# Weight quantisation with ScalarE's absolute values in bf16 and a bounded rounding summand in PSUM

## The diff under test

Scales: the block maximum goes to PSUM, is raised to a smallest value, and two bit operations give the scale and its inverse, where the bits of the exponent are flipped. The scaled elements are half of what they were, and the two later factors make up for it. Scales are made two pieces ahead, at the end of the rounding of a piece, with three buffers for the scale. Rounding: ScalarE writes 2^22 times the absolute values as bf16, VectorE bounds them above and below into a PSUM tile of two banks, and this bounded value is the summand that VectorE adds and subtracts. This replaces the masking of the exponent and its bounding and multiplication. ScalarE's copy of a transposed piece into the weights now comes behind the absolute values of the next piece but one in its order. Two small products of the attention move to another PSUM bank.

```diff
 SHRUNK = 2.0 ** 4
+W_GREW = 2.0
 PART_PRODUCTS = ((0, 0), (0, 1), (1, 0))
 TINY = 2.0 ** -120
-ROUND_STEP = 1.5 * 2.0 ** 22
+TO_ROUND = 2.0 ** 22
+LEAST_ROUND = TO_ROUND * 0.5 * (1 + 2.0 ** -6)
+MOST_ROUND = TO_ROUND * 2 * (1 + 2.0 ** -7)
+W_CLIP = 3.0
 SCALED = 2.0 ** 13
...
 
-        ps_rn, ps_z, ps_up, ps_down = bank("ps_rn"), bank("ps_z"), bank("ps_gate_up"), bank("ps_down")
-        ps_gi, ps_base, ps_route, ps_turn = bank("ps_gi"), bank("ps_base"), bank("ps_route"), bank("ps_turn")
+        ps_wide = ctx.enter_context(nc.psum_tensor("ps_rn_turn", [P, 1024], F32))
+        ps_rn, ps_turn = ps_wide[:, 0:512], ps_wide[:, 512:1024]
+        ps_z, ps_up, ps_down = bank("ps_z"), bank("ps_gate_up"), bank("ps_down")
+        ps_gi, ps_base, ps_route = bank("ps_gi"), bank("ps_base"), bank("ps_route")
         ps_gate = ps_up
...
         wy = [gi[:, u * PIECE:(u + 1) * PIECE] for u in range(2)]
-        wm = [gi[:, 2 * PIECE:3 * PIECE], sb("wm1", [P, PIECE])[:, :]]
+        w_abs, w_round = sb("w_abs", [P, PIECE], BF16)[:, :], ps_wide[:, :]
         wqn = [qfT_flat[:, u * PIECE:(u + 1) * PIECE] for u in range(2)]
-        wam, we, wnew, wsc, winv = ([sb(f"{x}{u}", [P, PIECE // MXB]) for u in range(2)]
-                                    for x in ("wam", "we", "wnew", "wsc", "winv"))
+        wam, w_least = ps_gi[:, 0:MXB], ps_gi[:, MXB:2 * MXB]
+        winv = [sb(f"winv{u}", [P, PIECE // MXB]) for u in range(2)]
+        wsc = [sb(f"wsc{u}", [P, PIECE // MXB]) for u in range(3)]
         wih_flat = wih[:, 0:KD, :].rearrange("p k n -> p (k n)")
...
         w_loaded = [sem(f"w_piece_loaded{u}") for u in range(2)]
-        w_kept_sc = sem("w_scale_kept")
-        w_small, w_y, w_m = sem("w_scales"), sem("w_scaled"), sem("w_round")
+        w_small, w_y, w_abs_ok = sem("w_scales"), sem("w_scaled"), sem("w_absolute")
+        w_round_ok, w_added = sem("w_rounding_ready"), sem("w_rounding_added")
         w_q, w_out, w_mm, w_ev = sem("w_rounded"), sem("w_quantised"), sem("w_turned"), sem("w_kept")
...
 
-            def piece(turn, u):
+            def keep_piece(turn, u):
                 ps = (ps_up, ps_z)[u]
                                      ACT.Copy).then_inc(w_ev, 1)
+
+            def absolute(turn, u):
+                act.wait_ge(w_y, count_piece(turn, u, 1))
+                wait(act, w_round_ok, count_piece(turn, u))
+                nc.scalar.activation(w_abs, wy[u], ACT.Abs, scale=TO_ROUND).then_inc(w_abs_ok, 1)
+
+            def piece(turn, u):
+                if (turn, u) == (0, 0):
+                    absolute(0, 0)
+                if (turn, u) != (TURNS - 1, 1):
+                    absolute(turn + u, 1 - u)
+                if (turn, u) != (0, 0):
+                    keep_piece(turn + u - 1, 1 - u)
+                if (turn, u) == (TURNS - 1, 1):
+                    keep_piece(turn, u)
 
...
                     act.wait_ge(at_pe, 4)
-                    nc.scalar.activation(acol[:, :], ps_gi[:, 0:1], ACT.Copy).then_inc(at_act, 1)
+                    nc.scalar.activation(acol[:, :], ps_base[:, 0:1], ACT.Copy).then_inc(at_act, 1)
                 if step != 5:
...
                     wait(act, inter_done, count(f, NF, s // 2))
-                    nc.scalar.activation(gs, ps_gate[:, :], ACT.Silu, scale=SHRUNK).then_inc(gs_done, 1)
+                    nc.scalar.activation(gs, ps_gate[:, :], ACT.Silu, scale=SHRUNK / W_GREW).then_inc(gs_done, 1)
                 for t, n, there in ((f, s // 2 - 2, F and s in (4, 6)), (e, s // 2 + 2, E and s in (0, 2))):
...
                 dve.wait_ge(w_loaded[u], (turn + 1) * 16)
-                v.tensor_reduce(wam[u][:, :], blocked(wst[u][:, :]), AX_X, ALU.max,
+                v.tensor_reduce(wam, blocked(wst[u][:, :]), AX_X, ALU.max,
                                 apply_absolute_value=True).then_inc(w_small, 1)
                 dve.wait_ge(w_small, k + 1)
-                v.tensor_scalar(we[u][:, :].bitcast(U32), wam[u][:, :].bitcast(U32), EXP_MASK, None,
+                v.tensor_scalar(w_least, wam, TINY, None, ALU.max).then_inc(w_small, 1)
+                dve.wait_ge(w_small, k + 2)
+                v.tensor_scalar(winv[u][:, :].bitcast(U32), w_least.bitcast(U32), EXP_MASK, EXP_MASK,
+                                ALU.bitwise_and, ALU.bitwise_xor).then_inc(w_small, 1)
+                wait(dve, w_out, count_piece(turn, u, -2))
+                v.tensor_scalar(wsc[count_piece(turn, u) % 3][:, :].bitcast(U32), w_least.bitcast(U32), EXP_MASK, None,
                                 ALU.bitwise_and).then_inc(w_small, 1)
-                dve.wait_ge(w_small, k + 2)
-                wait(dve, w_kept_sc, count_piece(turn, u, -1))
-                v.tensor_scalar(wnew[u][:, :], we[u][:, :], TINY, 0.25, ALU.max, ALU.mult).then_inc(w_small, 1)
-                dve.wait_ge(w_small, k + 3)
-                v.reciprocal(winv[u][:, :], wnew[u][:, :]).then_inc(w_small, 1)
 
 
-                if not (turn == TURNS - 1 and u == 1):
-                    scales(turn + u, 1 - u)
-                k = count_piece(turn, u) * 3
-                wait(dve, w_out, count_piece(turn, u, -1))
-                v.tensor_copy(wsc[u][:, :], wnew[u][:, :]).then_inc(w_kept_sc, 1)
-                dve.wait_ge(w_y, count_piece(turn, u, 1))
-                v.tensor_scalar(wm[u].bitcast(U32), wy[u].bitcast(U32), EXP_MASK, None,
-                                ALU.bitwise_and).then_inc(w_m, 1)
-                dve.wait_ge(w_m, k + 1)
-                v.tensor_scalar(wm[u], wm[u], 1.0, ROUND_STEP, ALU.max, ALU.mult).then_inc(w_m, 1)
-                dve.wait_ge(w_m, k + 2)
-
-                v.scalar_tensor_tensor(wy[u], wy[u], -6.0, wm[u], ALU.max, ALU.add).then_inc(w_m, 1)
-                dve.wait_ge(w_m, k + 3)
-                v.scalar_tensor_tensor(wy[u], wy[u], 4 * ROUND_STEP + 6.0, wm[u], ALU.min, ALU.subtract)\
+                dve.wait_ge(w_abs_ok, count_piece(turn, u, 1))
+                v.tensor_scalar(w_round, w_abs, LEAST_ROUND, MOST_ROUND, ALU.max, ALU.min).then_inc(w_round_ok, 1)
+                dve.wait_ge(w_round_ok, count_piece(turn, u, 1))
+                v.scalar_tensor_tensor(wy[u], wy[u], -W_CLIP, w_round, ALU.max, ALU.add).then_inc(w_added, 1)
+                dve.wait_ge(w_added, count_piece(turn, u, 1))
+                v.scalar_tensor_tensor(wy[u], wy[u], MOST_ROUND + W_CLIP, w_round, ALU.min, ALU.subtract)\
                     .then_inc(w_q, 1)
+                if turn < TURNS - 1:
+                    scales(turn + 1, u)
 
...
 
-                    scores = ps_gi[0:1, 0:P]
+                    scores = ps_base[0:1, 0:P]
                     dve.wait_ge(at_pe, 3)
...
                     wait(dve, x_mm, count(e, 1))
-                    v.scalar_tensor_tensor(x1[:, :], ps_down[:, :], SHRUNK * SHRUNK, xres[:, :], ALU.mult,
+                    v.scalar_tensor_tensor(x1[:, :], ps_down[:, :], (SHRUNK / W_GREW) ** 2, xres[:, :], ALU.mult,
                                            ALU.add).then_inc(x1_done, 1)
...
             scales(0, 0)
+            scales(0, 1)
             over_pieces(piece, nothing, attention, slot)
...
                 wait(pool, w_mm, count_piece(turn, u, -1))
-                g.tensor_tensor(blocked(wqn[u]), blocked(wy[u]), spread(wsc[u][:, :]), ALU.mult).then_inc(w_out, 1)
+                g.tensor_tensor(blocked(wqn[u]), blocked(wy[u]), spread(wsc[count_piece(turn, u) % 3][:, :]),
+                                ALU.mult).then_inc(w_out, 1)
 
...
                     pe.wait_ge(at_dve, 6)
-                    mm(ps_gi[0:1, 0:P], score[:, :], idf[:, :], start=True, stop=True).then_inc(at_pe, 1)
+                    mm(ps_base[0:1, 0:P], score[:, :], idf[:, :], start=True, stop=True).then_inc(at_pe, 1)
                 if step == 4:
                     pe.wait_ge(at_dve, 11)
-                    mm(ps_gi[:, 0:1], row[2], idf[0:1, 0:1], start=True, stop=True).then_inc(at_pe, 1)
+                    mm(ps_base[:, 0:1], row[2], idf[0:1, 0:1], start=True, stop=True).then_inc(at_pe, 1)
                 if step == 5:
                     for k in range(KD):

```

## What the kernel has to compute

```python
x = x + ffn0(cond0(x))      # cond0: block sums -> attention over 8 blocks -> projection, added to x, layernorm
x = x + ffn1(gru(cond, x))  # gru: 256 time steps; ffn1: base product + routed low-rank experts

# ffn0, with x of (16, 256, 512) and FF = 2048:
def quantize_mx(x, mfrac, max_norm):                     # blocks of 32 along the last axis
    scale = 2 ** (floor(log2(blockmax(abs(x)))) - 2)
    y = x / scale
    step = 2 ** (max(floor(log2(abs(y))), 0) - mfrac)    # ebits = 2
    return clip(round(y / step) * step, -max_norm, max_norm) * scale
q_act = lambda x: quantize_mx(x, 3, 7.5)
q_w = lambda w: quantize_mx(w, 1, 6.0)                   # the values 0, 0.5, 1, 1.5, 2, 3, 4, 6 and their negatives
inter = silu(q_act(x) @ q_w(w_gate).T) * (q_act(x) @ q_w(w_up).T)
y = q_act(inter) @ q_w(w_down).T
```

## Baseline

| | |
|---|---|
| median of 3 runs | 1827.99 us (1827.65 to 1829.74) |
| profiled execution: its own time, its span | 1829.66 us, 1827.8 us |
| busy over the span: PE, DVE, ACT, POOL | 87%, 83%, 36%, 28% |
| busy in 0 to 218 us: PE, DVE, ACT, POOL | 75.5, 205.8, 29.6, 109.5 us |
| granted TensorE clock, 0 to 218 us and behind | 0.65, 0.97 of full speed |
| DMA in 0 to 218 us | 131 GB/s |

### Profiler output for the unedited kernel

One profiled execution on the slowest core, in us unless ns is written; L12 is line 12 of the kernel. 1 busy time (PEld: TensorE's weight loads), 2 busy tenths in 40 slices (PEclk: granted clock), 3 DMA queues, 4 the chain that ended last, 5 costly groups with the idle time before them and its releaser, 6 DMA issues.

```text
span 1827.8 us, 76340 instructions
## 1 busy us (share of the span) xinstructions
PE 1595.1 (87%) x32908; PEld 1245.7 (68%) x32908; DVE 1512.8 (83%) x5651; ACT 662.1 (36%) x1712; POOL 512.6 (28%) x572
## 2 busy tenths in 40 slices
PE   5422247999999999999999999999999999999986
PEld 2211114787787778777777777877777777778874
DVE  8999988888888888888888888888888888887654
ACT  1111124444434343443434444344344444344331
POOL 4545423222222222222222222222222222221001
PEclk8755568999999999999999999999999999999997
DMA  6413120000101011000001000001010010000000
GB/s 246 169 63 133 55 92 30 26 15 32 32 32 32 32 32 32 32 32 32 27 31 32 32 32 32 32 32 32 31 32 32 32 32 32 27 19 23 31 15 19
DMA packets 35409, 80.10 MB, mean 44 GB/s; under 512 B 4864, under 2 KB 5248, under 8 KB 34688
## 3 DMA queue, kind: packets, MB, share of 16 engines
q1 hardware_dynamic: 28080, 63.09, 10.1%
q10 hardware_dynamic: 6992, 12.13, 1.9%
HBM read 58.43 MB, written 16.78 MB: 41 GB/s over the span
## 4 chain that ended last, share of the span: by engine, by line
PE 72%; DVE 23%; issue 3%; ACT 1%; DMA 1%; POOL 0%; DVEq 0%; ACTq 0%; SPq 0%; POOLq 0%
PE ps_rn L1257 22%; PE ps_gi L1151 11%; PE ps_z L1257 10%; PE ps_gate_up L1090 6%; PE ps_down L1108 6%; PE ps_base L1160 4%; PE ps_gate_up L1084 4%; PE ps_base L1204 3%; PE ps_route L1160 3%; DVE gi L570 2%; DVE gi L567 2%; DVE wam L544 1%; DVE gi L572 1%; DVE wm L567 1%; DVE fe L769 1%
## 5 line engine op out<-in xcount | busy, mean ns | idle before, releaser
L1257 PE MATMUL ps_rn<-hT,whh 128*128 128x32 f16 x16320 | 449.1, 176 | 37.3 <-DVE hT L707 37.1
L1257 PEld LDWEIGHTS ps_rn<-hT,whh 128*128 128x128 f16 x16320 | 434.9, 96 | 64.0 <-DVE hT L707 58.1
L979 POOL TENSOR_TENSOR qf<-f8c,fe 128x512 bf16<-128x512 bf16 x128 | 135.8, 1061 | 887.1 <-DVE f8c L786 867.6
L1151 PE MATMUL ps_gi<-x1T,wih 128*128 128x128 f16 x4608 | 288.6, 219 | 1.2 <-ACT gi L515 1.2
L1151 PEld LDWEIGHTS ps_gi<-x1T,wih 128*128 128x128 f16 x4608 | 270.3, 98 | 25.6 <-issue 1.5
L524 ACT ACTIVATE r_tanh<-r_pre,scale_half 128x64 f32<-128x64 f32 x256 | 89.0, 348 | 458.3 <-DVE r_pre L727 458.3
L1257 PE MATMUL ps_z<-hT,whh 128*128 128x32 f16 x8160 | 243.2, 176 | 0.0
L1257 PEld LDWEIGHTS ps_z<-hT,whh 128*128 128x128 f16 x8160 | 222.6, 96 | 0.0
L515 ACT ACTIVATE gi<-ps_gi,b_i,scale_x 128x128 f32<-128x128 f32 x384 | 144.7, 457 | 190.7 <-PE ps_gi L1151 190.7
L721 DVE TENSOR_TENSOR r_half<-ps_rn,gi 128x64 f32<-128x64 f32 x256 | 56.6, 221 | 135.4 <-PE ps_rn L1257 135.1
L1084 PE MATMUL ps_gate_up<-wq,qxT 128*128 128x512 bf16 x512 | 134.6, 385 | 14.2 <-DVE inter L801 14.2
(11 more groups left out here) (201 smaller groups left out, 2663.6 us busy)
## 6 DMA issues: line engine op xcount, KB each, us to landing
wih<-in_x_steps ACTq DMA_DIRECT2D x32, 256.0 KB, 5.4
xin<-in_x_steps SPq DMA_DIRECT2D x32, 256.0 KB, 3.7
xres<-in_x_steps SPq DMA_DIRECT2D x32, 256.0 KB, 3.3
x_dram<-x SPq DMA_DIRECT2D x32, 256.0 KB, 2.2
x_in<-x_dram SPq DMA_DIRECT2D x32, 256.0 KB, 2.8
out_rows<-y SPq DMA_DIRECT2D x32, 256.0 KB, 2.1
wst<-in_ffn_w SPq DMA_DIRECT2D x12, 512.0 KB, 3.3
sg_gs<-in_ffn_w SPq DMA_DIRECT2D x12, 512.0 KB, 3.6
```

The costliest lines, as they stand in the source:

```text
L979: g.tensor_tensor(blocked(qf[:, :]), blocked(f8c[:, :]), spread(fe16[:, :]), ALU.mult).then_inc(qf_done, 1)
L1151: last = mm(ps_gi[:, j * P:(j + 1) * P], wih_parts[:, k, at:at + P], x1T[:, x, k, :], start=k + w + x == 0, stop=k == KD - 1 and w == 1)
L1257: last = mm(ps[:, (at + j) * 2 * B:(at + j + 1) * 2 * B], whh[:, k, u, gate * D + j * P:gate * D + (j + 1) * P], hx(t)[:, 2 * k:2 * k + 2, ...
```

## Forecast, written ahead of the run

VectorE was taken to bound the quantisation stage: 57 us less work, minus 9.5, 9, 4 and 1 us of waits and delays, leaves 33.5 us won, so 1794 us, between 1779 and 1808.

## On the chip

Faster: a run takes 1.8% less time than it did.

| | before | after |
|---|---|---|
| median | 1827.9 us (1827.65 to 1829.74, 4 runs) | 1796.72 us (1795.21 to 1797.46, 4 runs) |
| profiled execution: its own time, its span | 1829.66, 1827.8 us | 1797.46, 1795.7 us |
| quantisation stage, to VectorE's first instruction behind it | 213.85 us | 181.97 us |
| VectorE busy, idle in the stage | 201.7, 12.2 us | 139.7, 42.3 us |
| ScalarE busy in the stage | 28.7 us | 51.0 us |

The kernel is 1.8% faster: ratio 0.9823, 95% interval 0.9811 to 0.9835. The stage is 213.85 - 181.97 = 31.9 us shorter and the span 32.1 us, so the 32 tiles behind the stage took the time that they took before. VectorE works 62.0 us less in the stage and stands idle 30.1 us more.

A forecast was written before the change was run, and what follows sets the result against it.

The forecast's parts named there:

- VectorE as what bounds the stage: First 218 us, 24 FFN weight pieces quantised: VectorE busy almost without a break, 8.09 us per piece.
- the tiles behind it as unchanged: The 32 tiles behind the quantisation stage run the same instructions, so the end moves by what the stage gives up.
- a piece at 5.7 us instead of 8.09: VectorE's work per quantised piece falls by 2.4 us, about 57 us over 24 pieces if VectorE stays fed.
- the three small instructions: In each piece, three small VectorE instructions at 0.27 us or less, part of the 5.7 us.
- Its condition that bounding a bf16 tile into PSUM costs what the other wide instructions do: VectorE's rounding: about 1.22 us over 128x1024; at 2.3 us or more, with late absolute values, nothing is left, about 1832 us.
- the 2.29 us bounding instruction as the largest loser: In VectorE's work per piece, this instruction was to lose the most time of all.
- a wait of about 9.5 us at the last attention step: VectorE waits there for ScalarE, which works in program order: copies 6.6 us apart, TensorE's products, a 1 us absolute value.
- The 6.6 us: Last attention step: claimed distance between the ends of two copies, 162.27 - 155.69, with a TensorE projection between them.
- some 9 us at the other hand-overs of the attention and the first x tile: Key projection, two softmax hand-overs and turning of the first x tile cost some 9 us more (estimate).
- TensorE's block sums set the pace in the first eight pieces: Sums take 8 x 0.79 = 6.3 us per piece, above 5.7, and ScalarE's queue hangs on them: about 4 us lost.
- one microsecond more at the first piece: First quantised piece: its chain is longer, costing one more microsecond.
- 23.5 us given back: Quantisation stage: the losses set against the 57 us, namely 9.5, 9, 4 and 1 us.

## Afterwards

### Why the prediction was right

The prediction was 1794 us; 1796.7 us was measured. The main cause is VectorE's work per piece of weight: the pitch of a piece was 8.09 us before and 5.33 us after, and VectorE worked 62.0 us less over the stage. Of that, 30.1 us were given back as idle time, because VectorE now waits for ScalarE. The largest single part is one operand: with only the rounding summand moved to PSUM in the kernel before, the stage was 24.6 us shorter, of 31.9 us for the whole change.

- The prediction took VectorE as what bounds the stage, and the tiles behind it as unchanged. Right: the stage got 31.9 us shorter and the span 32.1 us.
- It put a piece at 5.7 us instead of 8.09, 57 us in all. Mis-sized, too low a gain: the three small instructions took about 0.19 us each, not 0.27, which makes 5.45 us of work per piece, and VectorE's busy time fell by 62.0 us. Its condition that bounding a bf16 tile into PSUM costs what the other wide instructions do held: 1.22 us.
- It named the 2.29 us bounding instruction as the largest loser. Right, but its reason was not stated, and the new price was taken over from other instructions. The old one was long because it shared access to SBUF with GpSimd: in all 24 pieces it ended 0.54 to 0.56 us behind a GpSimd instruction, also where that one was shorter and the bounding took 1.42 us. With only the summand moved to PSUM in the kernel before, the instruction took 1.23 us and the kernel 1804.2 us against 1830.65 us, 24.6 us less in the stage. With the summand back in SBUF in the changed kernel, the time was 1812.6 us on the same chip, where the changed kernel would take about 1798 us (estimate from its ratio), and the stage 13.3 us longer. There the addition of two SBUF tiles was held in 14 of 24 pieces. The Trainium skill, SBUF — State Buffer, section "Who interferes with whom", states an exclusive lock: VectorE in a 2-port mode, or with two SBUF inputs against a GpSimd instruction that reads SBUF, and GpSimd fully block each other. The trace agrees with that rule in both forms: bounding from SBUF to SBUF (2.28 us), and addition of two SBUF tiles (2.81 us).
- It expected a wait of about 9.5 us at the last attention step. Right: 10.1 us. With the absolute value placed ahead of the attention step it was 5.9 us. (The 6.6 us that it read as the distance between the ends of two copies run from the start of the first to the end of the second; the ends are 6.0 us apart.)
- It expected some 9 us at the other hand-overs of the attention and the first x tile. Right in kind: 3.3, 1.3, 1.8 and 5.0 us, 11.5 us in all; the same edit removed all four, and the kernel took 1780.3 us.
- It let TensorE's block sums set the pace in the first eight pieces, at 8 x 0.79 = 6.3 us per piece, and cost about 4 us. This step failed. 0.79 us is the mean duration of one product, and the products overlap: all 64 kept TensorE busy for 40.3 us before, 5.0 us per piece, and for 34.9 us after, 4.4 us per piece. With the eight transposes of a piece, about 0.6 us, that is 5.0 us after the change, less than VectorE's 5.33 us. The sums cost one wait of 0.81 us, behind ScalarE's copy of the finished sums. What VectorE did wait for there, 7.9 us at the fourth piece, was the time of 15 DMA issues, 10.9 us of ScalarE's queue. With these dealt out over six pieces the wait vanished and the stage was 5.9 us shorter; late pieces took back 4.0 us. The prediction saw ScalarE's queue as a chain of waits and left out the time of its own issues.
- It expected one microsecond more at the first piece. Right within a microsecond: VectorE waited 1.4 us there, where it had not waited before.

The steps of the sum were right in kind but for one. That the total came out within 3 us is in part luck: both sides were too small, 62 instead of 57 us won and 30 instead of 23.5 us given back, and 4 us for a wait that was not there stood in for one of 7.9 us that the sum did not have.

### What to carry to other kernels

An instruction that lasts longer than another of its width should be laid beside GpSimd's timeline: if its end follows GpSimd's end by a fixed amount, moving one operand to PSUM is to be tried before taking away arithmetic. By itself that one operand shortened the stage by 24.6 us here, and the remaining rewrite on top of it, with one more engine in the chain of each piece, by 7.3 us. Such shares hang on the order: with the operand put back into SBUF in the finished kernel the stage was only 13.3 us longer. The additions and subtractions lost 23.8 us, but the bounding itself was 8.0 us shorter over the stage and 2.4 us fell into waits for ScalarE. When a slack engine is put on the critical path, everything in its program order comes along, its DMA issues included: first move the new critical instruction ahead of the long waits in that order (15 us of the stage here), and only then count the gain. When a pace is estimated from a table of groups, divide the busy time by the number of pieces; the mean duration of one instruction counts overlapping ones twice.

### What the runs showed of the hardware

- The hold works in both directions. In the timelines shown, GpSimd's scaling lasted 2.24 or 2.25 us where it began inside a VectorE instruction that shares access (the mask of 0.68 us; a product of two SBUF tiles), and 1.91 us where it did not. A VectorE instruction over 128x8 with two inputs in SBUF took 1.87 us, with its end at 87.05 beside GpSimd's end at 87.02, in this timeline of the changed kernel:

```profile
84.33 0.93 DVE L593 TENSOR_TENSOR whh<-whh 128x512 f32<-128x512 f32 x1
84.78 2.24 POOL L969 TENSOR_TENSOR gi<-sg_gs,winv 128x1024 f32<-128x1024 f32 x1
...
85.18 1.87 DVE L595 TENSOR_TENSOR b_i<-b_i,b_h 128x8 f32<-128x8 f32 x1
```

- The place of an operand works both ways. A bounding instruction over 128x1024 took 0.68 or 0.69 us from SBUF to SBUF with no GpSimd instruction beside it, 1.21 to 1.23 us into PSUM in every piece, and 2.28 us (fp32 input, kernel before) from SBUF to SBUF beside GpSimd's scaling.
- A DMA issue on ScalarE took 0.45 us at first and up to 1.22 us further on in the row of fifteen, in a stretch with the DMA engines 0.94 busy. The cause stays open: with the issues dealt out and the DMA engines 0.99 busy, the one that had taken 1.22 us took 0.45 us, and another 1.19 us. The Trainium skill, DMA: Bandwidth & Descriptors, section "Issuing engines are not separate DMA queues", calls the time to initiate a DMA usually small relative to the DMA itself; one issue is, beside the 3.1 to 7.3 us from issue to landing of these loads, but fifteen in order were 10.9 us, and that was the longer of the two here.
